# Early-fusion transformer layer: the experts' mixture summed in two halves, on GpSimd and then on VectorE

## The edit

The products are stored with the expert outermost. A new GpSimd instruction at slot 30 adds experts 0 and 1 to experts 2 and 3, in place, 768 elements on each partition. At slot 31 VectorE waits for that instruction and adds the two halves, 384 elements each, where it had a reduction over 1536 elements.

```diff
-        MIXP = sb("MIXP", [P, HEADS * TILES, D, EXPERTS])
+        MIXP = sb("MIXP", [P, EXPERTS, HEADS * TILES, D])
...
-                                pool.tensor_tensor(MIXP[:, k6, :, :].rearrange("p k d e -> p k e d"),
+                                pool.tensor_tensor(MIXP[:, :, k6, :].rearrange("p e k d -> p k e d"),
                                                    RAW[:, n, :, 0:RAWC].rearrange("p t (e c) -> p t e c", e=EXPERTS)[:, :, :, 0:D],
                                                    W4[:, k6, :].rearrange("p k (e o) -> p k e o", o=1).broadcast_to((P, TILES, EXPERTS, D)),
                                                    ALU.mult).then_inc(S("mixed"), 1)
+                        if slot == DEN_AT + 9 + HEADS:
+                            pool.wait_ge(S("mixed"), HEADS * (b + 1))
+                            pool.tensor_tensor(MIXP[:, 0:2, :, :].rearrange("p e k d -> p (e k d)"),
+                                               MIXP[:, 0:2, :, :].rearrange("p e k d -> p (e k d)"),
+                                               MIXP[:, 2:4, :, :].rearrange("p e k d -> p (e k d)"), ALU.add).then_inc(S("mix_halved"), 1)
...
                         if slot == MIX_AT:
-                            dve.wait_ge(S("mixed"), HEADS * (b + 1))
-                            stage(dve.reduce_sum(Y[:, :, :], MIXP[:, :, :, :], AX.X), "mixture")
+                            dve.wait_ge(S("mix_halved"), b + 1)
+                            stage(dve.tensor_tensor(Y[:, :, :], MIXP[:, 0, :, :], MIXP[:, 1, :, :], ALU.add), "mixture")
```

## The program it belongs to

```python
qkv = jnp.einsum('bnest,bntd->bnesd', att, v)            # att: softmax(scores) per head n, expert e
out = jnp.transpose(qkv, (0, 1, 3, 2, 4)).reshape(b, nh, s, ne * d)
gs = jax.nn.softmax(jnp.einsum('bnsf,nef->bnse', out, gate_w) + gate_b[None, :, None, :], axis=-1)
mixed = jnp.einsum('bnsed,bnse->bnsd', out.reshape(b, nh, s, ne, d), gs)
hn = layernorm(mixed + resid, ln_g, ln_b)
# then two small matmuls, a second layernorm and a gate
```

## Baseline

| | before |
|---|---|
| median of 3 runs | 1475.87 us |
| the profiled execution, its own time | 1478.75 us |
| its span in the trace | 1476.9 us |
| TensorE busy | 1330.8 us (90%) |
| VectorE busy | 1206.0 us (82%) |
| ScalarE busy | 925.6 us (63%) |
| GpSimd busy | 748.0 us (51%) |
| chain that ended last | TensorE 65%, VectorE 20%, ScalarE 6%, issue 4%, GpSimd 3% |

### Profiler output for the unedited kernel

How to read it: one execution, slowest core, us unless ns; L and a number is a source line. 1 busy time by engine, 2 the same in 40 slices (tenths; PEclk the granted TensorE clock), 3 DMA queues, 4 the chain that set the end, 5 groups by cost and what they waited for, 6 DMA issues and landing times.

```text
span 1476.9 us, 32155 instructions
## 1 busy us (share of the span) xinstructions
PE 1330.8 (90%) x12106; PEld 787.7 (53%) x12170; DVE 1206.0 (82%) x2375; ACT 925.6 (63%) x2023; POOL 748.0 (51%) x968
## 2 busy tenths in 40 slices
PE   5998579999999999999999999999999999999761
PEld 4886335555555555555555555555545555555331
DVE  6774598788989898989898998989898989888333
ACT  2544137766766677767676767676667767666740
POOL 4543224355555646565645465556565555543542
PEclk8999799999999999999999999999999999999985
DMA  6200651503333333333333333241414233330000
GB/s 237 94 34 2 78 68 21 65 12 45 44 39 49 40 49 39 49 39 49 40 49 39 50 37 51 28 56 21 58 20 56 27 51 37 40 49 2 7 6 5
DMA packets 59634, 65.85 MB, mean 45 GB/s; under 512 B 20312, under 2 KB 58200, under 8 KB 58456
## 3 DMA queue, kind: packets, MB, share of 16 engines
q1 hardware_dynamic: 59048, 62.59, 28.7%
q10 hardware_dynamic: 432, 1.20, 0.2%
HBM read 13.38 MB, written 2.90 MB: 11 GB/s over the span
## 4 chain that ended last, share of the span: by engine, by line
PE 65%; DVE 20%; ACT 6%; issue 4%; POOL 3%; DMA 1%; SPq 0%; POOLq 0%; ACTq 0%; DVEq 0%
PE PS L1214 16%; PE PS L1176 14%; PE PS L1191 12%; DVE NM L852 10%; PE PS L1226 4%; ACT PT L669 3%; PE PS L1194 3%; POOL S L602 2%; PE PS L1304 2%; PE PS L1312 2%; DVE NP L852 1%; PE PS L1357 1%; DVE S L875 1%; DVE YC L878 1%; PE PS L1334 1%
## 5 line engine op out<-in xcount | busy, mean ns | idle before, releaser
L669 ACT ACTIVATE PT<-PS 128x392 f32<-128x392 f32 (+3 forms) x1408 | 685.6, 522 | 239.0 <-PE PS L1176 230.3
L852 DVE TENSOR_REDUCE NM<-PS 128x1 f32<-128x452 f32 (+4 forms) x1216 | 677.9, 587 | 88.2 <-PE PS L1194 48.6
L1191 PE MATMUL PS<-KA,QA 125*128 125x452 bf16 (+5 forms) x2048 | 488.0, 290 | 42.4 <-DVE NM L852 16.1
L1176 PE MATMUL PS<-QA,KA 128*128 128x392 bf16 (+3 forms) x1344 | 459.4, 344 | 38.8 <-ACT PT L669 38.1
L519 POOL TENSOR_SCALAR_AFFINE_SELECT PT<-PT 128x512 f32<-128x512 f32 (+1 forms) x384 | 252.8, 668 | 254.8 <-ACT PT L669 251.8
L1214 PE MATMUL PS<-PT,VA 128*32 128x196 f32 (+4 forms) x5120 | 304.9, 365 | 0.6 <-POOL PT L519 0.6
L1191 PEld LDWEIGHTS PS<-KA,QA 125*128 125x128 bf16 (+1 forms) x2048 | 187.2, 100 | 158.1 <-DVE NM L852 61.3
L1176 PEld LDWEIGHTS PS<-QA,KA 128*128 128x128 bf16 (+1 forms) x1408 | 142.6, 102 | 216.4 <-ACT PT L669 120.5
L1194 PE MATMUL PS<-MASKB,IDB 128*128 128x128 bf16 (+3 forms) x896 | 226.0, 252 | 0.0
L1214 PEld LDWEIGHTS PS<-PT,VA 128*32 128x32 f32 x5120 | 137.1, 109 | 148.1 <-issue 118.9
L602 POOL TENSOR_TENSOR S<-S,NEG_HALF 128x24 f32<-128x24 f32 x32 | 136.9, 4279 | 2.7
(11 more groups left out here) (204 smaller groups left out, 1454.8 us busy)
## 6 DMA issues: line engine op xcount, KB each, us to landing
QA<-Q SPq DMA_DIRECT2D x192, 177.0 KB, 6.4
X<-in_x SPq DMA_DIRECT2D x8, 1176.0 KB, 7.0
KA<-K SPq DMA_DIRECT2D x128, 44.2 KB, 6.8
KA<-K2B SPq DMA_DIRECT2D x64, 44.2 KB, 6.9
MT<-MK SPq DMA_DIRECT2D x64, 44.2 KB, 4.4
out<-OUT SPq DMA_DIRECT2D x16, 160.0 KB
H<-in_txt SPq DMA_DIRECT2D x8, 256.0 KB, 7.5
QA<-NT SPq DMA_DIRECT2D x32, 33.2 KB
```

The lines of the kernel that those rows point to most:

```text
L669: act.activation(PT[j][0:r, e0:e0 + ne, lo - j * P:lo - j * P + w], PS[0:r, ring_bank(S_BANKS, p, slot), 0:ne * w].rearrange("p (e w) -> p ...
L852: dve.tensor_reduce(dst, PS[0:r, ring_bank(M_BANKS, 1 - p, slot), 0:ne * w].rearrange("p (e w) -> p e w", e=ne), AX.X, ALU.max, negate=Tru ...
L1176: pe.matmul(PS[0:r, ring_bank(S_BANKS, p, slot), 0:ne * w], KA[p][:, n, j * P:j * P + r], QA[p][:, h0:h0 + ne, lo:lo + w], start=True, sto ...
L1191: mm = pe.matmul(bank[:, e * w:(e + 1) * w], QA[q][0:P - MROWS, n * EXPERTS + e0 + e, s0:s0 + r], KA[q][0:P - MROWS, n, lo:lo + w], start= ...
```

## On the chip

Run time went up by 2.4%.

| | before | after |
|---|---|---|
| median | 1475.90 us (4 runs) | 1512.58 us (4 runs, 1509.37 to 1513.15) |
| ratio, 95% interval | | 1.024 (1.0224 to 1.0255) |
| the profiled execution, its own time / span | 1478.75 / 1476.9 us | 1512.09 / 1510.0 us |
| VectorE busy | 1206.0 us | 1192.5 us |
| GpSimd busy | 748.0 us | 774.3 us |

The change costs 36.7 us in the medians, 33.3 us between the two profiled executions. VectorE has 13.5 us less to do, and the kernel is 2.4% slower. The forecast was 1505 us, 1489 to 1513, so the result lies inside the range, at its upper end.

What follows compares the result with a forecast made beforehand. VectorE was taken to set the pace around the mixture, though TensorE has the larger share of the chain. 29 us for 13 images, 2 us for the last three and 0 to 3 us gained gave about +29 us: 1505 us, 1489 to 1513.

Steps and rivals of the forecast that it cites:

- The sign and the mechanism: At the mixture: VectorE waits for GpSimd's addition behind the cast and subtraction; 0.91 chance of slower by over 0.2%.
- GpSimd's addition: At slot 30: the new 768-element addition takes 1.87 us, by the nearest row, ending near 548.45 us.
- 2.2 us per image: VectorE's next maximum after the mixture starts near 549.0 us in place of 546.76 us; 13 images make 29 us.
- VectorE's own addition: At the mixture: adding 384 elements takes 0.55 us, about 1.2 us less per image than the reduction.
- cast and subtraction: GpSimd's work in slot 30, from its last product at 545.05 us until 546.57 us, ahead of the new addition.
- The products stored without a stride: GpSimd's products before the mixture may end a little sooner, worth 0 to 3 us.
- The last three images: They lack the cast in this slot; the addition alone costs 1.87 + 0.5 against 1.7 us, together 2 us.
- GpSimd's other work: Masks pushed back by 1.9 us have slack before TensorE needs them, so nothing is added.
- The rival in the forecast: VectorE's delay absorbed, or GpSimd's addition much shorter; 1.2 us per image saved, about 1457 us; faster had chance 0.05.

## Review

### Why the prediction was right, and which steps were off

**The sign and the mechanism.** The forecast was that GpSimd's addition would stand behind the cast and the subtraction of its slot, that VectorE would wait for it, and that each of 13 images would lose what it waits beyond its own saving. The main cause is shown: with the first addition moved to VectorE, the rest of the change in place, the kernel took 1476.48 us against 1474.71 us of the kernel before on that chip, so the 36.7 us loss is the price of having that addition on GpSimd. With it on GpSimd but ahead of the cast and the subtraction the kernel took 1489.26 us, 14.6 us above the kernel before: about 22 us are its place in GpSimd's order and about 15 us are what it costs even there. In the trace after, VectorE sat 3.3 us idle at the mixture of 13 images, with GpSimd's addition as releaser, where it had come straight from its maxima.

**The size.** Forecast were 2.2 us per image and +29 us; from the first mixture to the fourteenth (counted from VectorE's last instruction on the gate, just ahead of GpSimd's products) the traces of before and after have 13 images of 76.95 and of 79.53 us, 2.58 us more each and 33.5 us together. That is nearly all of what lies between the two profiled executions, 33.3 us. The medians lie 36.7 us apart because the profiled execution of the kernel before, 1478.75 us, was 2.9 us above its median, and that of the kernel after 0.5 us below its own. Between the last product and VectorE's next maximum it is 4.32 us against 1.71 us, 2.61 us more. The mis-sized term is VectorE's own addition. It was put at 0.55 us by another addition of the same size, and it took 0.97 us wherever a GpSimd mask had started just ahead of it; in the last image, without such a mask, it took 0.56 us. The other terms fit: GpSimd's addition 1.81 us against 1.87 us, cast and subtraction 1.59 us against 1.52 us. In the order of this kernel the 0.4 us went onto the chain, 13 x 0.4 = 5 us. The products stored without a stride were put at 0 to 3 us: they took 838 ns in place of 899 ns, but from the start of the first to the end of the last it was 3.83 us against 3.87 us, 0.5 us in 13 images.

**The last three images.** Forecast at +2 us. From the mixture of the fourteenth image to the end of the program the traces have 166.59 us after and 166.52 us before, so nothing was lost there, and this term missed. Its 2 us too much hide part of the 5 us too little above. VectorE did wait for GpSimd's addition, 0.89, 2.43 and 5.21 us, where the reduction had waited 0, 0.58 and 3.37 us for the products; why that cost nothing stays open.

**GpSimd's other work.** The forecast counted nothing for masks pushed back by 1.9 us, because they have slack before TensorE needs them. That slack is there: TensorE waited 0.6 us for masks in the whole trace, before and after alike. But it isn't all that counts. An addition on GpSimd that nobody reads, put into the kernel before at that place, cost 15.1 us; memsets of the same length, which read nothing, cost 4.8 us. A GpSimd instruction that reads SBUF is not free for VectorE, and the forecast had no term for that. With the unread addition VectorE's next addition took 1.58 us in place of 0.55 us, and with the memsets 0.55 us. In the changed kernel itself VectorE waits for that very addition, so this cost and the wait cannot be added up; there it shows as the 0.97 us, beside the mask that follows.

The Trainium skill, "SBUF — State Buffer", section "Who interferes with whom", says: "A DVE instruction with two SBUF inputs contends with a GpSimd instruction that reads SBUF", and not with one that only writes. By that rule the additions are held and the maxima, which read PSUM, are not; these runs agree, with 1.58 us beside GpSimd's addition and 0.55 us beside the memsets. The Trainium skill, "SBUF — State Buffer", section "SBUF: two separate sides", says that whichever starts first gets the shared pair of ports for the whole instruction and the other is blocked. Two leads agree with that as to which one is lengthened: in the changed kernel GpSimd's mask started 0.08 us ahead of VectorE's addition, and the addition took 0.97 us in place of 0.56 us; with GpSimd's addition ahead of the cast, VectorE's addition started 0.05 us ahead of the cast, and the cast took 0.86 us in place of 0.49 us.

**What a saving on VectorE would have brought.** The rival in the forecast, 1457 us, took it that 1.2 us saved per image would reach the end. They would not. With GpSimd's addition ahead of the cast and VectorE's own two slots later the wait for GpSimd was gone in 14 of 16 images, and the kernel took 1484.06 us against 1474.71 us, 9.4 us more. VectorE then waited 1.17 us for the scores behind TensorE's weighted sums of 1.40 us, which had lain under the reduction; over the whole trace its waits for such scores were 52.2 us, where the kernel before had 33.9 us. The chain of before ran through VectorE there, but TensorE was nearly as late: in the kernel before it waited only 0.33 to 0.40 us per image for VectorE behind the mixture. The chain tells that a delay will count, not that a saving will. VectorE also lost time beside GpSimd's masks and subtraction: its addition of Y and R took 1.00 us and a scaled subtraction 0.85 us, both 0.55 us before. How much of the 9.4 us that is, no run shows.

### What to carry to other kernels

Before work is moved from VectorE to GpSimd, look at the gap between GpSimd's last product and VectorE's taking it up: at 0.08 us there is no room for a new link of 1.8 us, and what already stands in GpSimd's slot is paid as well. Count each VectorE instruction with two SBUF operands near a GpSimd instruction that reads SBUF at its held duration, not at its median. And read beside the chain how late the next engine is: a saving on one engine is worth little where the next one is only tenths of a microsecond behind, though a delay can be paid in full, as here with 2.61 us at the mixture and 2.58 us per image.

### What the runs showed of the hardware

A held instruction does not show as idle time of its engine but as a longer one: 1.58 us for 0.55 us of work, beside the GpSimd addition that nobody reads. The effect is easily missed in a table of idle times and releasers.

VectorE's delay also stalled TensorE, and in ten of 13 images the granted clock fell right after. TensorE and then the windows around it in the kernel after (us, busy us of PE, PEld, DVE, ACT, POOL with instructions in brackets, granted clock, DMA share, GB/s):

```profile
554.98 0.39 PE L1181 MATMUL PS<-QA,KA 128*128 128x512 bf16 x1
557.72 0.36 PE L1196 MATMUL PS<-KA,QA 125*128 125x452 bf16 x1 [2.35 <-DVE NM L857]
```

```profile
555.00:557.00 2.00, 0.37 (x1) 0.07 (x1) 0.84 (x1) 1.01 (x2) 2.00 (x3) 1.00 0.00 0
557.00:559.00 2.00, 1.28 (x10) 1.15 (x11) 2.00 (x5) 0.08 (x1) 0.62 (x1) 1.00 0.00 0
559.00:561.00 2.00, 2.00 (x13) 1.72 (x12) 1.91 (x5) 1.19 (x3) 1.34 (x2) 0.52 0.00 0
561.00:563.00 2.00, 2.00 (x6) 1.02 (x5) 2.00 (x5) 0.92 (x3) 0.00 (x0) 0.62 0.00 0
563.00:565.00 2.00, 2.00 (x22) 0.58 (x20) 2.00 (x4) 1.81 (x5) 0.82 (x2) 1.00 0.03 8
```

TensorE stood still for 2.35 us, waiting for VectorE, and 1.3 us after it went on the granted clock was 0.52, the lower of its two levels, 1.2 GHz, for most of 4 us. Over a whole image the mean was 0.96 to 0.98 in ten of the 13 images and 1.00 in three; in the kernel before it was 1.00 in all 13. TensorE stood still for the same 2.35 us in the three images at 1.00, so the stall alone doesn't decide. The lower clock cost little in most images: against the same image of the kernel before, the three at 1.00 lost 2.34 to 2.92 us and the nine at 0.98 lost 1.33 to 2.94 us; the one at 0.96 lost 3.55 us. It doesn't explain the 36.7 us. With GpSimd's addition ahead of the cast and VectorE's own two slots later, the two runs with a mean clock of 0.962 and 0.958 were 8 to 12 us longer than the three at 0.970 to 0.973; neither of the two has a trace, so what the clock cost there isn't shown.
